# Reordered loads and queues in a fused attention and mixture-of-experts kernel

## The diff under test

In attention, VectorE reduces the first two groups of maxima ahead of the reciprocal and division of the block before; the residual sum and its statistics stand earlier; the low part of the transposed rows `xnt` is subtracted at the end of the step in which they are transposed instead of in the next one, and ScalarE copies their high part before its last `turned`. TensorE issues the last transposes of a step ahead of the query projection. After attention, VectorE places the token list before anything else of the shared groups, and SyncE's queue issues the next chunks before the `og` load, and `xg` two steps ahead, before the store of the step. The pair of groups for the back is loaded right after the front ones.

```diff
 # ScalarE, attention
                     turned(t, 2)
+                b = t - 3
+                if live(b, NB):
+                    act.wait_ge(xnt_mm, b + 1)
...
+                    act.activation(xnt[o][:, 0], xnt_ps, ACT.Copy).then_inc(xnt_hi, 1)
+                if live(t, NB):
                     turned(t, 3)
...
 # VectorE, attention
+                if live(t, NB):
+                    maxima(t, par, 0)
+                    maxima(t, par, 1)
                 b = t - 1
                 if live(b, NB):
                     dve.wait_ge(av_mm, GRP * b + GRP)
...
-                if live(t, NB):
-                    maxima(t, par, 0)
-                    maxima(t, par, 1)
-                b = t - 4
-                if live(b, NB):
-                    dve.wait_ge(xnt_hi, b + 1)
-                    dve.tensor_tensor(xnt[par][:, 1], xnt_ps, xnt[par][:, 0], ALU.subtract).then_inc(xnt_ready, 1)
+                b = t - 2
+                if live(b, NB):
+                    dve.wait_ge(oproj_mm, b + 1)
...
+                    dve.scalar_tensor_tensor(out=x2[par][:], in0=o_ps, scalar=v["tgate"][:, 0:1], in1=xr[par][:],
+                                             op0=ALU.mult, op1=ALU.add).then_inc(x2_ready, 1)
                 b = t + 1   # then: low parts of q and k, maxima 2, statistics, maxima 3, aggregate, logits
...
                 if live(t, NB):
                     turned(t, 2)
+                b = t - 3
+                if live(b, NB):
+                    dve.wait_ge(xnt_hi, b + 1)
+                    dve.tensor_tensor(xnt[o][:, 1], xnt_ps, xnt[o][:, 0], ALU.subtract).then_inc(xnt_ready, 1)
+                if live(t, NB):
                     turned(t, 3)
 # TensorE, attention
                     attend(t, 1, par)
+                if live(t, NB):
+                    turn(t, 3)
                 b = t + 2
                 if live(b, NB):
                     pe.wait_ge(acts_ready, b + 1)
                     project(b, par, 0, WQ)
                 if live(t, NB):
-                    turn(t, 3)
                     attend(t, 2, par)
 # SyncE, shared and expert steps
-                if is_front(j):
-                    for k in range(2):
-                        wait(sp, w_split[k], j)
-                        sp.dma_start(v["chunk_sb"](stage[k], k == 1), v["chunk_dram"](EARLY + 2 * j + k, k)).then_inc(w_staged[k], 16)
-                b = j + 1
-                if (is_front(b) and b >= 2) or is_back(b):
-                    if b == BACK:
-                        sp.wait_ge(h_mm, FB // 2 * NFRONT)
-                    else:
-                        sp.wait_ge(h_mm, FB // 2 * (b - 1))
-                    for i in range(GB):
-                        sp.dma_start(xg[o][:, i, :],
...
                 if isinstance(j, int) and j == 0:
+                    load_chunks(0)
                     load_og(0, 0)
+                if is_front(j + 2) or is_back(j + 2) and is_back(j):
+                    sp.wait_ge(h_mm, FB // 2 * (j + 1))
+                    load_xg(j + 2, par)
+                if isinstance(j, int) and j == NFRONT + 1:
+                    sp.wait_ge(h_mm, FB // 2 * NFRONT)
+                    load_xg(BACK, BACK % 2)
+                    load_xg(BACK + 1, 1 - BACK % 2)
...
                 if is_front(j + 1):
+                    load_chunks(j + 1)
                     load_og(j + 1, j + 1)
...
+            def load_chunks(j):
+                for k in range(2):
+                    wait(sp, w_split[k], j)
+                    sp.dma_start(v["chunk_sb"](stage[k], k == 1), v["chunk_dram"](EARLY + 2 * j + k, k)).then_inc(w_staged[k], 16)
+
+            def load_xg(b, par):
+                for i in range(GB):
+                    sp.dma_start(xg[par][:, i, :],
+                                 v["xnt_dram"][(group(b) * GB + i) * P:(group(b) * GB + i + 1) * P, :]).then_inc(xg_loaded[par], 16)
 # VectorE, shared and expert steps
                 if isinstance(j, int) and j == 0:
                     choose()
+                    place()
+                    # (and the scaling of sgate and bs2_sb, which stood ahead of all steps)
...
-                if isinstance(j, int) and j == 0:
-                    place()
```

More of the change, by code:

```diff
@@ L424, in step @@
                     turned(t, 2)
+                b = t - 3
+                if live(b, NB):
+                    act.wait_ge(xnt_mm, b + 1)
+                    wait(act, xnt_stored[o], 16 * half(b, o))
+                    wait(act, lr_mm, b - 1)
+                    act.activation(xnt[o][:, 0], xnt_ps, ACT.Copy).then_inc(xnt_hi, 1)
+                if live(t, NB):
                     turned(t, 3)
@@ L431, in step @@
                                    ACT.Copy).then_inc(v_hi, 1)
-                b = t - 3
-                if live(b, NB):
[L434 to L437, removed]
                 b = t + 2
@@ L499, in step @@
                                       rec[:].unsqueeze(2).to_broadcast([P, NH, DH]), ALU.mult).then_inc(on_ready, 1)
-                if live(t, NB):
-                    maxima(t, par, 0)
-                    maxima(t, par, 1)
-                b = t - 4
+                b = t - 2
                 if live(b, NB):
-                    dve.wait_ge(xnt_hi, b + 1)
-                    dve.tensor_tensor(xnt[par][:, 1], xnt_ps, xnt[par][:, 0], ALU.subtract).then_inc(xnt_ready, 1)
+                    dve.wait_ge(oproj_mm, b + 1)
+                    dve.wait_ge(res_loaded[par], 16 * half(b, par) + 16)
+                    wait(dve, x2_stored[par], 16 * half(b, par))
+                    wait(dve, xn2_ready, b - 1)
+                    dve.scalar_tensor_tensor(out=x2[par][:], in0=o_ps, scalar=v["tgate"][:, 0:1], in1=xr[par][:],
+                                             op0=ALU.mult, op1=ALU.add).then_inc(x2_ready, 1)
                 b = t + 1
@@ L520, in step @@
                 if live(b, NB):
[L521 to L526, removed]
+                    dve.wait_ge(x2_ready, b + 1)
+                    dve.bn_stats(st2[par][:], x2[par][:]).then_inc(ln2_self, 1)
                 if live(t, NB):
                     maxima(t, par, 3)
-                b = t - 2
                 if live(b, NB):
-                    dve.wait_ge(x2_ready, b + 1)
-                    dve.bn_stats(st2[par][:], x2[par][:]).then_inc(ln2_self, 1)
+                    wait_apart(dve, spare, ln2_self, b + 1)
+                    dve.bn_aggr(mv2[par][:], st2[par][:]).then_inc(ln2_stats, 1)
                 b = t - 4
@@ L537, in step @@
                                       1 / WSCALE, None, ALU.mult).then_inc(lr_ready, 1)
[L538 to L541, removed]
                 if live(t, NB):
@@ L819, in step @@
                 o = 1 - par
-                if is_front(j):
-                    for k in range(2):
-                        wait(sp, w_split[k], j)
-                        sp.dma_start(v["chunk_sb"](stage[k], k == 1), v["chunk_dram"](EARLY + 2 * j + k, k)).then_inc(w_staged[k], 16)
-                b = j + 1
-                if (is_front(b) and b >= 2) or is_back(b):
-                    if b == BACK:
-                        sp.wait_ge(h_mm, FB // 2 * NFRONT)
-                    else:
-                        sp.wait_ge(h_mm, FB // 2 * (b - 1))
-                    for i in range(GB):
-                        sp.dma_start(xg[o][:, i, :],
-                                     v["xnt_dram"][(group(b) * GB + i) * P:(group(b) * GB + i + 1) * P, :]).then_inc(xg_loaded[o], 16)
                 if isinstance(j, int) and j == 0:
+                    load_chunks(0)
                     load_og(0, 0)
+                if is_front(j + 2) or is_back(j + 2) and is_back(j):
[5 more added lines that the diff above has]
+                    load_xg(BACK + 1, 1 - BACK % 2)
                 if isinstance(j, int) and j == NFRONT - 1:
@@ L1117, in step @@
                     choose()
+                    place()
+                    dve.tensor_scalar(sgate[:], tgate[:, 1:2], SHARED_SCALE / WSCALE, None, ALU.mult)
+                    dve.wait_ge(v["shared_b_loaded"], 32)
+                    then(dve.tensor_scalar(bs2_sb[:], bs2_sb[:], tgate[:, 1:2], SHARED_SCALE, ALU.mult, ALU.mult))
                 b = j + 1
@@ L1177, in turned_low @@
                 dve.tensor_tensor(xbt[1][:], xbt_ps, xbt[0][:], ALU.subtract).then_inc(xbt_ready, 1)
-            dve.tensor_scalar(sgate[:], tgate[:, 1:2], SHARED_SCALE / WSCALE, None, ALU.mult)
-            dve.wait_ge(v["shared_b_loaded"], 32)
-            then(dve.tensor_scalar(bs2_sb[:], bs2_sb[:], tgate[:, 1:2], SHARED_SCALE, ALU.mult, ALU.mult))
             steps(dve, 0, LOOPS, LAST, step)
```

## What the kernel has to compute

```python
# x, ctx: (32, 128, 256) float32; 16 heads of 16; 8 experts, F = 1024, top 2 of 8
x = x + tanh(g_xattn) * attention(layernorm(x), ctx, ctx)     # with w_q, w_k, w_v, w_o and biases
t = layernorm(x).reshape(4096, 256)
probs = softmax(t @ Wg)
vals, idx = top_k(probs, 2)
weights = vals / (sum(vals) + 1e-9)
y_e = silu(t @ W1[e] + b1[e]) @ W2[e] + b2[e]                 # for the two chosen experts e
shared = silu(t @ Ws1 + bs1) @ Ws2 + bs2                      # for every token
x = x + tanh(g_ffn) * (sum_e weights_e * y_e + 0.1 * shared)
```

## Where the time went without the edit

| what | us |
|---|---|
| median of three runs (lowest, highest) | 1177.53 (1175.18, 1179.88) |
| the profiled execution's own time | 1188.14 |
| its span | 1186.3 |
| TensorE busy | 948.0 (80%) |
| ScalarE busy | 635.8 (54%) |
| VectorE busy | 613.6 (52%) |
| GpSimd busy | 362.2 (31%) |
| 284 to 470 us (attention without chunks): TensorE / VectorE / ScalarE busy | 137.32 / 135.76 / 120.00 of 186 |
| 560 to 600 us (front groups): TensorE busy, granted clock | 12.66 of 40, 0.67 |
| 645 to 1090 us (experts): TensorE busy | 445.00 of 445 |
| GpSimd's wait for the first token list, up to 626.47 us | 53.4 |

### Profiler output for the unedited kernel

One profiled execution on the slowest core, in us unless ns is written; L12 is line 12 of the kernel. 1 busy time (PEld: TensorE's weight loads), 2 busy tenths in 40 slices (PEclk: granted clock), 3 DMA queues, 4 the chain that ended last, 5 costly groups with the idle time before them and its releaser, 6 DMA issues.

```text
span 1186.3 us, 29529 instructions
## 1 busy us (share of the span) xinstructions
PE 948.0 (80%) x10046; PEld 827.9 (70%) x10047; DVE 613.6 (52%) x1084; ACT 635.8 (54%) x1442; POOL 362.2 (31%) x437
## 2 busy tenths in 40 slices
PE   3777787877887765544466999999999999999775
PEld 2666676766776654533355989998999899888664
DVE  3878887788778864533132333233323323333564
ACT  2877777777677753322242545555554555555331
POOL 5132233322232311677202311111111111104675
PEclk9888878777789976877777999999999999999898
DMA  2222323222121113443242211111111111203665
GB/s 93 73 94 92 110 97 102 88 88 90 59 77 57 59 46 106 105 63 63 23 132 91 60 54 44 50 47 53 44 46 51 46 52 44 55 28 112 195 186 157
DMA packets 82886, 92.98 MB, mean 78 GB/s; under 512 B 18617, under 2 KB 70978, under 8 KB 82818
## 3 DMA queue, kind: packets, MB, share of 16 engines
q1 hardware_dynamic: 72162, 72.31, 21.0%
q0 software_dynamic: 8864, 18.66, 6.0%
q10 hardware_dynamic: 1792, 1.09, 0.3%
HBM read 62.88 MB, written 29.14 MB: 78 GB/s over the span
## 4 chain that ended last, share of the span: by engine, by line
PE 39%; DMA 9%; DVE 4%; issue 4%; POOL 3%; SPq 2%; ACT 1%; DVEq 0%; POOLq 0%
PE ps L90 12%; PE ps L91 12%; PE ps L92 12%; DMA b_sb<-in_w 4%; POOL yg L955 3%; PE ps L1223 1%; DMA x_dram<-og 1%; DMA xg<-xnt_dram 1%; DMA yg<-ydisp,pos_all 1%; DVE og L1101 1%; DMA og<-x_dram 1%; DVE w_l L1128 1%; ACT a_h L990 0%; DVE a_l L1124 0%; DMA out<-og 0%
## 5 line engine op out<-in xcount | busy, mean ns | idle before, releaser
L980 ACT ACTIVATE a<-ps,b_sb 128x256 f32<-128x256 f32 x312 | 130.5, 470 | 174.7 <-PE ps L92 174.7
L1124 DVE TENSOR_TENSOR a_l<-a,a_h 128x2048 f16<-128x2048 f32 x55 | 126.1, 2292 | 152.7 <-ACT a_h L990 142.5
L944 POOL DMA_INDIRECT xb<-xrow,tokg x78 | 77.0, 987 | 381.3 <-PE ps L1223 162.9
L90 PE MATMUL ps<-xbt_h,w_h 128*128 128x256 f16 x624 | 170.1, 273 | 1.6 <-DVE xbt_l L1177 1.6
L91 PE MATMUL ps<-w_l,a_h 128*128 x624 | 170.1, 273 | 0.0
L91 PE MATMUL ps<-xbt_l,w_h 128*128 128x256 f16 x624 | 170.1, 273 | 0.0
L90 PE MATMUL ps<-w_h,a_h 128*128 x624 | 170.1, 273 | 0.0
L92 PE MATMUL ps<-w_h,a_l 128*128 x624 | 170.1, 273 | 0.0
L92 PE MATMUL ps<-xbt_h,w_l 128*128 128x256 f16 x624 | 170.1, 273 | 0.0
L400 ACT ACTIVATE w_h<-ps,mx 128x128 f32<-128x128 f32 x512 | 143.0, 386 | 30.8 <-DVE mx L480 30.8
L90 PE MATMUL ps<-xg,ws_h 128*128 128x256 f16 x256 | 76.2, 298 | 86.2 <-DMA xg<-xnt_dram 84.3
(11 more groups left out here) (204 smaller groups left out, 2587.0 us busy)
## 6 DMA issues: line engine op xcount, KB each, us to landing
ydisp<-og SPq DMA_DIRECT2D x39, 256.0 KB, 2.1
stage<-in_w SPq DMA_DIRECT2D x16, 512.0 KB, 3.7
b_sb<-in_w SPq DMA_DIRECT2D x16, 512.0 KB, 7.4
og<-x_dram SPq DMA_DIRECT2D x48, 128.0 KB, 3.5
xs<-in_x SPq DMA_DIRECT2D x32, 128.0 KB, 2.1
cs<-in_ctx SPq DMA_DIRECT2D x32, 128.0 KB, 2.2
xr<-in_x SPq DMA_DIRECT2D x32, 128.0 KB, 2.1
x_dram<-x SPq DMA_DIRECT2D x32, 128.0 KB, 1.7
```

Of the source, the lines that this page charges most:

```text
L90: eng.matmul(out, stationary[0], moving[0], start=start, stop=False)
L980: ins = act.activation(a32[:, f * R:(f + 1) * R], h_ps(f), ACT.Silu, scale=1 / WSCALE, bias=b1_sb[:, bass.ds(own_e * FB + f, 1)] if is_exp ...
L1124: dve.tensor_tensor(a[par][1][:], a32[:], a[par][0][:], ALU.subtract).then_inc(a_ready, 1)
```

## On the chip

New time over old: 0.9265, so faster.

The changed kernel takes 1091.6 us (median of four runs, 1085.98 to 1096.41) against 1178.35 us (1175.18 to 1179.88): a ratio of 0.9265, 95% interval 0.9216 to 0.9314.

A forecast was written before the change was run, and what follows sets the result against it. Bounds: in attention the TensorE, VectorE, ScalarE round trip; in the front groups SyncE's queue and load latency; in expert steps, unchanged, TensorE. 1177.5 - 21 (attention) - 35 (front) - 3 (back) = 1118.5 us; predicted 1118, range 1096 to 1146.

The forecast's parts named there:

- Attention gains 0.65 us a step, 21 us in all: Attention: the reordering was counted at 0.65 us a step over 32 steps, 21 us, far less than the wait removed.
- The sum of 0.65 us: Attention, per step: the net gain counted from earlier maxima and last transposes, against later maxima 2 and 3.
- The wait for the subtraction on the transposed rows goes away: Attention: TensorE's wait of 1.9 us in each of 26 steps for the low part of xnt is taken away.
- The maxima start 0.6 us sooner where the division stood ahead of them: Attention steps that split a chunk: reciprocal and division, about 0.6 us, no longer stand ahead of the first maxima.
- Maxima 2 and 3 come later and cost something: Attention: maxima 2 and 3 move behind division, residual and statistics, a cost set against the gains within 0.65 us a step.
- The front groups gain 35 us, since the chunk no longer waits for the store to land, and the back 3: Front groups: 35 us from chunks and xg loads issued earlier, less the list's cost; back: rows loaded earlier, 3 us.
- where I had counted 28: Front groups: chunks issued ahead of the og load take the store's 7 us out of four steps, some 28 us.
- Placing the list first costs 3 us: Front groups: the token list placed first delays the first split by 6.5 us and costs about 3 us.
- The other side, 1194 us: Bunched loads land later, the front gains nothing, later maxima cost 0.5 us a step; slower by over 0.5%: 0.02.

## Review

### Why the prediction was wrong

The main cause of the measured outcome: attention's steps fell from 13.15 to 11.06 us, and of these 2.1 us at least 1.0 is TensorE's clock. In the kernel before, TensorE waited for a subtraction on VectorE in each step, 1.9 us on average. In the steps in which a weight chunk is split as well the wait was 2.1 to 2.5 us, and the matmuls behind the wait ran at the lower of the clock's two levels, 1.2 instead of 2.4 GHz: a granted clock of 0.50 for about 5 us of a step, 0.80 as the mean from 80 to 284 us. Twelve matmuls whose result nobody reads, placed into that gap with every wait and order of the kernel before kept, brought 1176.21 us down to 1152.64 us and the same 15 steps to 12.17 us (175.40 to 358.02). The extra matmuls may cost time themselves, so the 1.0 us that they bring back is a lower bound of what the low clock cost. Where the kernel before had the full clock already, they gained nothing: four late steps took 47.45 us without them and 47.54 us with them. By the Trainium skill (TensorE: Matmul & The Clock Gate, What's actually happening) the slow level is the resting state and activity lifts it; the extra matmuls agree, with 0.99 in place of 0.80.

The rest is the order of the queues itself. Late steps, which had a granted clock of 1.00 in the kernel before already, took 11.7 to 12.0 us there and take 10.9 us at 1.00 in the changed one. With all of attention changed but that subtraction left behind the maxima, a step with a chunk at 1.00 took 11.9 us, against 10.9 us with the subtraction moved too: at the full clock that move alone is worth 1.0 us a step.

Point by point:

- **Attention gains 0.65 us a step, 21 us in all, "far less than the wait removed".** This step failed. The attention part alone, with all behind it as before, took 1126.92 us against 1181.49: 55 us. The sum of 0.65 us has no term for the 1.9 us of waiting that it takes away and none for the clock; both were put at nothing without a reason. The signs were in the profile before: chunk steps of 13.7 us at a granted clock of 0.75 beside late steps of 11.7 us at 1.00, and right behind the last chunk two steps without one that still took 12.9 and 13.3 us at 0.73 and 0.74. With the clock held up and the chunk still there, a step is 12.42 us, so of the difference between 13.7 and 11.7 us the chunk explains 0.7 us and the clock 1.2. The change took off 87 us where 59 were forecast; attention gave 34 us more than its forecast, the rest 7 less.
- **The wait for the subtraction on the transposed rows goes away.** It does, from 50.1 to 2.9 us. But its price is no fixed one: with this move alone the kernel took 1162.73 us, 19 us less; all other moves of attention without it took 1150.89 us, 31 us less; together 55. The parts act on one loop over three engines and on one clock, so neither part's price is its share.
- **The maxima start 0.6 us sooner where the division stood ahead of them.** Done alone, this made the kernel slower, 1191.63 us against 1181.49. The subtraction that TensorE waited for came no sooner, and the late steps stayed at a clock of 0.78 and 13.6 us, where those of the kernel before had come back to 1.00. The 0.6 us existed on VectorE and not on the path.
- **Maxima 2 and 3 come later and cost something.** They do come later (the third group stands 3.3 instead of 2.6 us behind the first pair), and no run isolates what that costs. It didn't stop a full-clock step from being 10.9 us.
- **The front groups gain 35 us, since the chunk no longer waits for the store to land, and the back 3.** Right in mechanism, a little high in size: the whole change gains 31 us beyond its attention part. With the chunks alone put back behind the load of the output rows, the kernel took 1112.11 us, 21 us more than the changed one, where I had counted 28; in that run the transposed rows, which stand behind the chunks in the queue, came later too. The chunk's load still sets the pace: between 400 and 540 us it is 36% of the chain that ended last. What is left, some 10 us for early rows, list and back together, no run tells apart.
- **Placing the list first costs 3 us.** No such cost shows in the profiles: from VectorE's first operation behind attention to the start of the first sum of a shared group it took 29.8 us before and 29.4 us after. The forecast missed that the scaling of the shared bias, with its 5.41 us of waiting for a load, moved behind the list as well.
- **The other side, 1194 us.** It did not come. The chunk loads landed after 7.7 us by the median, before after 7.4 (the longest 19.3 against 15.8), and five front steps took 94.7 us instead of 130.6.

### What to carry to other kernels

Read the granted clock of single steps before pricing a wait of TensorE: if steps with the same instructions have two lengths and two clocks, removing a recurring wait can pay the wait and the difference between the clocks. The cheapest test is to fill the gap with matmuls into an unread part of the accumulator; if the kernel gets faster with more work, and steps that had the full clock already keep their length, the clock was part of the price. And in a DMA queue that runs in order, look at what stands behind a wait for a landing: moving the load that sets the pace ahead of that wait, and with it the rows behind it, was worth 21 us here with one pair of lines exchanged.

### What the runs showed of the hardware

A wait of TensorE of 2.1 us in a step of 13.7 us went with a granted clock of 0.50 for about 5 us; with the wait partly filled (0.9 us left) every step from 88 to 404 us ran at 1.00. The length of the wait alone does not settle it. Late steps of the kernel before waited 1.7 to 1.8 us and ran at 1.00. And the kernel with all of attention's moves but that of the subtraction had both kinds of step with the same wait of 1.75 us, 11.9 us at 1.00 and 13.6 us at 0.75, and stayed in one kind for several steps in a row. At a granted clock of 0.74 to 0.76 a step took 13.3 to 14.0 us in the three kernels that keep the wait: the one before, the one with only the maxima moved, and this one. Why a run goes over from one kind to the other when it does, no run here shows.

The Trainium skill (TensorE: Matmul & The Clock Gate, Loop structure matters more than you think) says of a copy by VectorE out of the accumulator, with the next matmuls following immediately, that it "doesn't break PE warmth". In the kernel before they did not follow immediately: TensorE waited 2.14 us for VectorE's subtraction out of the accumulator, and the granted clock behind the wait was 0.50. In the changed kernel that wait is 2.9 us in all instead of 50.1, the same subtraction is still done in every step, and the granted clock from 80 to 238 us is 0.97, which agrees.
